# A code table normalised as it leaves PSUM, tile 0 scaled by ScalarE, and the first diagonals shared out anew

### Which function is being tuned?

```python
lora_delta = lora_B @ lora_A * (32.0 / 64.0)
cb = codebook / clip(max(abs(codebook)), 1e-8)
scale = exp(scale_log)
normalized = (weight + lora_delta).reshape(O, I // 128, 128) / scale
thresholds = (cb[:-1] + cb[1:]) * 0.5
idx = searchsorted(thresholds, normalized, side='left')
w_eff = (cb[idx] * scale).reshape(O, I) + lora_delta
x = x + ((x @ w_eff.T) @ dequantised_4bit.T + bias)
x = x + swiglu_ffn(x @ W.T + b + per_sample_lora(x))
```

### Which lines change?

- The codes are spread over the partitions by a matmul with a row of 0.5 instead of 1.0, so that PSUM holds the halved codes. VectorE copies them and works out thresholds and steps unnormalised; the reciprocal of the peak is made beside the tree.
- ScalarE multiplies by that reciprocal as it copies the table from PSUM, in three copies (high part, steps, thresholds).
- Tile 0 is divided by its scale by ScalarE, ahead of the table copies; VectorE divides tile 1 alone. Before, VectorE divided tiles 0 and 1 in one operation.
- Diagonals of jump 0: ScalarE instead of VectorE. Jumps 1, 2, 4: ScalarE; 3, 5: GpSimd. Before: 1, 4, 5 and 2, 3.
- The four copies of the low-rank product (`lora_scaled`) follow ScalarE's loop.
- Fewer warm-up matmuls, and the two matmuls that open the accumulators of tiles 2 and 3 come earlier; the sum of tile 3 comes one comparison later.

```diff
--- before.py
+++ after.py
@@ -25,9 +25,10 @@
 LORA0 = 32.0 / 64.0
 GRP = 32
 WARM_START = 4
-WARM_MORE = 5
-WARM_FILL = 3
+WARM_MORE = 3
+WARM_FILL = 1
 TINY = 1e-8
+LIMIT = 3.4028234663852886e38
 R1 = 16
 LORA1 = 32.0 / 16.0
 SLOTS = 32
@@ -71,10 +72,12 @@
         con = sb("con", [P, C_N], F32)
         ones = sb("ones", [CODES, P], F32)
         codes_in = sb("codes_in", [1, CODES + 1], F32)
-        half = sb("half", [P, CODES], F32)
-        code = sb("code", [P, CODES], F32)
+        halves = sb("halves", [1, P], F32)
+        code = sb("code", [P, CODES + 1], F32)
+        code0 = sb("code0", [P, 1], F32)
         peak = sb("peak", [P, 1], F32)
         rpeak = sb("rpeak", [P, 1], F32)
+        rhalf = sb("rhalf", [P, 1], F32)
         step = sb("step", [P, CODES], F32)
         bound = sb("bound", [P, CODES + 1], F32)
         fresh = sb("fresh", [P, CODES], F32)
@@ -240,11 +243,11 @@
 
             pool.wait_ge(con_in, 16)
             pool.wait_ge(s["jump_read"], 1)
-            fixed_part(2, 0, jump, CODES + 2)
+            fixed_part(3, 0, jump, CODES + 3)
             pool.wait_ge(s["jump_lo_made"], 1)
-            fixed_part(2, 1, jump_lo, 2)
-            fixed_part(3, 0, jump, CODES + 3)
             fixed_part(3, 1, jump_lo, 3)
+            fixed_part(5, 0, jump, CODES + 5)
+            fixed_part(5, 1, jump_lo, 5)
 
             pool.wait_ge(slots_in, 16)
             for b in range(B // 2, B):
@@ -289,6 +292,11 @@
                 act.activation(diag_fixed[:, e, i, :], con[:, C_ID:C_ID + P], ACT.Copy, scale=src[:, col:col + 1]
                                ).then_inc(s["diag_act"], 1)
 
+            def first_part(i, src, col):
+
+                act.activation(diag_fixed[:, 0, i, :], con[:, C_ID:C_ID + P], ACT.Copy, scale=src[:, col:col + 1]
+                               ).then_inc(s["diag_first"], 1)
+
             def lora_scaled(t):
 
                 act.wait_ge(s["q_sum"], t + 1)
@@ -302,29 +310,31 @@
                     ins = act.activation(q[:, t, at], q[:, t, at], ACT.Copy, scale=rscale[:, t * CG + g:t * CG + g + 1])
                 ins.then_inc(s["q_made"], 1)
 
+            act.wait_ge(s["rscale_made"], 1)
+            by_scale(0)
             act.wait_ge(con_in, 16)
             act.wait_ge(s["jump_made"], 1)
-            act.activation(jump[:, :], bank[1][:, 0:2 * CODES], ACT.Copy).then_inc(s["jump_read"], 1)
-            act.activation(jump_hi[:, :], bank[1][:, CODES:2 * CODES], ACT.Copy).then_inc(s["jump_hi_made"], 1)
+            steps = slice(CODES, 2 * CODES)
+            act.activation(jump_hi[:, :], bank[1][:, steps], ACT.Copy, scale=rpeak[:, 0:1]).then_inc(s["jump_hi_made"], 1)
+            act.activation(jump[:, steps], bank[1][:, steps], ACT.Copy, scale=rpeak[:, 0:1]).then_inc(s["jump_read"], 1)
+            act.activation(jump[:, 0:CODES], bank[1][:, 0:CODES], ACT.Copy, scale=rhalf[:, 0:1]
+                           ).then_inc(s["jump_read"], 1)
             act.wait_ge(s["jump_read"], 1)
-            fixed_part(1, 0, jump, CODES + 1)
+            first_part(0, jump, CODES)
             act.wait_ge(s["jump_lo_made"], 1)
-            fixed_part(1, 1, jump_lo, 1)
-            lora_scaled(0)
-            lora_scaled(1)
-            for e in (4, 5):
+            first_part(1, jump_lo, 0)
+            for e in (1, 2, 4):
                 fixed_part(e, 0, jump, CODES + e)
                 fixed_part(e, 1, jump_lo, e)
+            by_scale(2)
+            by_scale(3)
             act.wait_ge(s["pairs_made"], 2)
             more = act.value_load(npairs[0:1, 0:1], min_val=1, max_val=CODES // 2 - 3)
-            act.wait_ge(s["rscale_made"], 1)
-            by_scale(2)
-            by_scale(3)
-            lora_scaled(2)
-            lora_scaled(3)
             with act.Fori(0, more) as j:
                 diagonal(2 * j + 6, 2 * j + 6, 0)
                 diagonal(2 * j + 7, 2 * j + 7, 1)
+            for t in range(KT):
+                lora_scaled(t)
 
             def w2t_high(t):
 
@@ -508,23 +518,19 @@
 
             dve.memset(idle[:, :], 0.0).then_inc(s["idle_set"], 1)
             dve.memset(codes_in[0:1, CODES:CODES + 1], TINY)
+            dve.memset(halves[:, :], 0.5)
             dve.memset(ones[:, :], 1.0).then_inc(s["ones_set"], 1)
-            dve.memset(bound[:, 0:1], -2.0)
-            dve.memset(bound[:, CODES:CODES + 1], 2.0)
+            dve.memset(bound[:, 0:1], -LIMIT)
+            dve.memset(bound[:, CODES:CODES + 1], LIMIT)
             dve.memset(step[:, CODES - 1:CODES], 0.0)
             link(dve.memset(fresh[:, CODES - 1:CODES], 0.0))
 
-            codes = bank[3][:, 0:CODES]
+            halved = code[:, 0:CODES]
             dve.wait_ge(s["codes_made"], 1)
-            link(dve.tensor_reduce(peak[:, :], bank[3][:, 0:CODES + 1], AX_X, ALU.max, apply_absolute_value=True))
-            link(dve.reciprocal(rpeak[:, :], peak[:, :]))
-            half_made = mark(dve.tensor_scalar(half[:, :], codes, rpeak[:, 0:1], 0.5, ALU.mult, ALU.mult))
-            dve.tensor_scalar(code[:, :], codes, rpeak[:, 0:1], None, ALU.mult).then_inc(s["code_read"], 1)
-
-            after(half_made)
-            bound_made = mark(dve.tensor_tensor(bound[:, 1:CODES], half[:, 0:CODES - 1], half[:, 1:CODES], ALU.add))
+            dve.tensor_copy(code[:, :], bank[3][:, 0:CODES + 1]).then_inc(s["code_read"], 1)
             dve.wait_ge(s["code_read"], 1)
-            step_made = mark(dve.tensor_tensor(step[:, 0:CODES - 1], code[:, 1:CODES], code[:, 0:CODES - 1],
+            bound_made = mark(dve.tensor_tensor(bound[:, 1:CODES], halved[:, 0:CODES - 1], halved[:, 1:CODES], ALU.add))
+            step_made = mark(dve.tensor_tensor(step[:, 0:CODES - 1], halved[:, 1:CODES], halved[:, 0:CODES - 1],
                                                ALU.subtract))
             after(bound_made)
 
@@ -533,19 +539,28 @@
             root = bound[:, CODES // 2:CODES // 2 + 1]
             left, right = (bound[:, i:i + 1] for i in (CODES // 4, 3 * CODES // 4))
             dve.tensor_tensor(left, left, root, ALU.min)
-            link(dve.tensor_tensor(right, right, root, ALU.max))
+            sides_made = mark(dve.tensor_tensor(right, right, root, ALU.max))
+            peak_made = mark(dve.tensor_reduce(peak[:, :], code[:, :], AX_X, ALU.max,
+                                               apply_absolute_value=True))
+            after(sides_made)
             d = CODES // 8
             while d:
                 mid = bound[:, d:CODES:2 * d]
                 higher = mark(dve.tensor_tensor(mid, mid, bound[:, 0:CODES - d:2 * d], ALU.max))
                 if d == CODES // 8:
+                    after(peak_made)
+                    rpeak_made = mark(dve.reciprocal(rpeak[:, :], peak[:, :]))
+                elif d == CODES // 16:
+                    after(rpeak_made)
+                    code0_made = mark(dve.tensor_scalar(code0[:, :], halved[:, 0:1], rpeak[:, 0:1], None, ALU.mult))
+                else:
                     dve.wait_ge(s["scale_made"], 1)
                     dve.reciprocal(rscale[:, :], scale[:, :]).then_inc(s["rscale_made"], 1)
-                elif d == CODES // 16:
-                    dve.tensor_scalar(base0[:, :], scale[:, :], code[:, 0:1], None, ALU.mult
-                                      ).then_inc(s["base_made"], 1)
                 after(higher)
-                link(dve.tensor_tensor(mid, mid, bound[:, 2 * d:CODES + 1:2 * d], ALU.min))
+                lower = mark(dve.tensor_tensor(mid, mid, bound[:, 2 * d:CODES + 1:2 * d], ALU.min))
+                if d == CODES // 16:
+                    rhalf_made = mark(dve.tensor_scalar(rhalf[:, :], rpeak[:, :], 0.5, None, ALU.mult))
+                after(lower)
                 d //= 2
 
             def diagonal_sum(col, i, src, mask):
@@ -564,6 +579,7 @@
             diagonal_sum(rank, 0, fresh, C_TRI)
             after(fbound_made)
             picked = mark(diagonal_sum(bound_c, 2, fbound, C_ID))
+            after(rhalf_made)
             count_made = mark(dve.tensor_reduce(peak[:, :], fresh[:, :], AX_X, ALU.add))
             after(picked)
             iota = con[0:CODES, C_IOTA:C_IOTA + CODES]
@@ -579,11 +595,6 @@
                 dve.wait_ge(s["delta_made"], t + 1)
                 return dve.scalar_tensor_tensor(out=q[:, t, :], in0=delta[t][:, :], scalar=LORA0, in1=w0[:, t, :],
                                                 op0=ALU.mult, op1=ALU.add).then_inc(s["q_sum"], 1)
-
-            def first_part(i, src, col):
-
-                dve.tensor_scalar(diag_fixed[:, 0, i, :], con[:, C_ID:C_ID + P], src[:, col:col + 1], None, ALU.mult
-                                  ).then_inc(s["diag_first"], 1)
 
             def levels(high):
 
@@ -620,29 +631,29 @@
                 dve.tensor_scalar(above[:, parity, LOW, :], q[:, LOW, :], jump[:, bass.ds(col, 1)], None,
                                   ALU.is_gt).then_inc(s["above_low"], 1)
                 dve.wait_ge(s["high_used"], e - 5)
```

(49 more changed lines are left out.)

### What did one profiled run look like?

How to read it: one execution, slowest core, us unless ns; L and a number is a source line. 1 busy time by engine, 2 the same in 40 slices (tenths; PEclk the granted TensorE clock), 3 DMA queues, 4 the chain that set the end, 5 groups by cost and what they waited for, 6 DMA issues and landing times.

```text
span 250.2 us, 3436 instructions
## 1 busy us (share of the span) xinstructions
PE 245.2 (98%) x1126; PEld 199.4 (80%) x1126; DVE 117.1 (47%) x226; ACT 108.7 (43%) x207; POOL 21.2 (8%) x31
## 2 busy tenths in 40 slices
PE   7999999999999999999999999999999999999995
PEld 3467688888889888888888888888888888888894
DVE  4989989996413223223332223334522333222255
ACT  2576589743221515433533443443344344334230
POOL 1646464000000000000000000000000000000000
PEclk9999999999999999999999999999999999999999
DMA  6997269940000000000000000000400000000005
GB/s 173 280 350 197 58 179 404 374 130 0 0 3 0 0 0 0 3 0 1 0 0 0 0 0 0 0 0 0 168 4 0 0 0 0 0 0 0 0 0 168
DMA packets 10863, 15.58 MB, mean 62 GB/s; under 512 B 3620, under 2 KB 6692, under 8 KB 10852
## 3 DMA queue, kind: packets, MB, share of 16 engines
q1 hardware_dynamic: 9732, 13.77, 17.2%
q0 software_dynamic: 832, 1.57, 1.9%
q10 hardware_dynamic: 288, 0.11, 0.2%
HBM read 13.35 MB, written 2.10 MB: 62 GB/s over the span
## 4 chain that ended last, share of the span: by engine, by line
PE 94%; DVE 4%; issue 1%; DVEq 0%
PE bank L1014 20%; PE bank L1013 20%; PE bank L1059 9%; PE bank L1057 9%; PE bank L937 8%; PE bank L938 8%; PE bank L939 8%; PE bank L902 3%; PE bank L910 2%; PE bank L954 1%; DVE above L602 1%; PE bank L1045 1%; PE bank L1047 1%; PE bank L1029 1%; PE bank L1028 1%
## 5 line engine op out<-in xcount | busy, mean ns | idle before, releaser
L1013 PE MATMUL bank<-c_hi,gu_w 128*128 128x512 f32 x216 | 84.2, 390 | 0.0
L1014 PE MATMUL bank<-c_lo,gu_w 128*128 128x512 f32 x216 | 84.1, 389 | 0.0
L805 DVE TENSOR_TENSOR h<-gact,bank 128x512 f32<-128x512 f32 x27 | 18.6, 689 | 85.4 <-PE bank L1014 84.4
L1013 PEld LDWEIGHTS bank<-c_hi,gu_w 128*128 128x128 f32 x216 | 40.5, 188 | 8.4
L1014 PEld LDWEIGHTS bank<-c_lo,gu_w 128*128 128x128 f32 x216 | 40.6, 188 | 8.3
L1057 PE MATMUL bank<-h_hi,d_w 128*128 128x512 f32 x104 | 40.5, 390 | 0.0
L1059 PE MATMUL bank<-h_lo,d_w 128*128 128x512 f32 x104 | 40.5, 389 | 0.0
L466 ACT ACTIVATE gact<-bank 128x512 f32<-128x512 f32 x27 | 16.2, 598 | 43.1 <-PE bank L1014 43.1
L472 ACT ACTIVATE h_hi<-h 128x512 fp32r<-128x512 f32 x27 | 17.1, 632 | 40.8 <-DVE h L805 40.8
L809 DVE TENSOR_TENSOR h_lo<-h,h_hi 128x512 fp32r<-128x512 f32 x27 | 18.7, 693 | 9.8 <-ACT h_hi L472 9.8
L1057 PEld LDWEIGHTS bank<-h_hi,d_w 128*128 128x128 f32 x104 | 19.5, 188 | 4.1
(11 more groups left out here) (145 smaller groups left out, 324.4 us busy)
## 6 DMA issues: line engine op xcount, KB each, us to landing
x<-in_x SPq DMA_DIRECT2D x4, 512.0 KB, 11.3
wg_raw<-in_wg SPq DMA_DIRECT2D x1, 1792.0 KB, 7.4
wu_raw<-in_wu SPq DMA_DIRECT2D x1, 1792.0 KB, 14.2
wd_raw<-in_wd SPq DMA_DIRECT2D x1, 1792.0 KB, 14.1
out_t<-x SPq DMA_DIRECT2D x7, 256.0 KB, 2.3
w<-in_w SPq DMA_DIRECT2D x4, 256.0 KB, 4.6
w_raw<-in_w SPq DMA_DIRECT2D x1, 1024.0 KB, 15.1
q<-in_q SPq DMA_DIRECT2D x1, 512.0 KB, 6.5
```

Source lines behind the costliest of these rows:

```text
L805: dve.tensor_tensor(h[:, parity, :], gact[:, parity, :], bank[2 * parity + 1][:, :], ALU.mult).then_inc(s["h_made"], 1)
L1013: pe.matmul(bank[2 * parity + part][:, :], w, c_hi[:, k, tok], start=(k == 0), stop=False)
L1014: mm = pe.matmul(bank[2 * parity + part][:, :], w, c_lo[:, k, tok], start=False, stop=(k == KT - 1))
```

### How fast was the old version?

| what | us |
|---|---|
| median of three runs (lowest to highest) | 251.84 (251.76 to 252.32) |
| profiled execution, its own time | 251.84 |
| its span in the profile | 250.2 |
| PE busy in the span | 245.2 (98%) |
| PEld busy | 199.4 (80%) |
| DVE busy | 117.1 (47%) |
| ACT busy | 108.7 (43%) |
| POOL busy | 21.2 (8%) |

### Did it help?

Change in run time: -0.41%.

The changed kernel took 250.96 us (median of 22 executions), the kernel before 251.91 us in the same runs; the ratio is 0.9959 with a 95% interval of 0.9949 to 0.9970. One of the 22 took 872.43 us and is left out of the ratio. The profiled executions, 251.84 and 250.74 us, are 1.10 us apart.

A forecast was written before the change was run, and what follows sets the result against it. TensorE was taken to bound the kernel, nearly unbroken from the first comparison on, so the gain is an earlier accumulation: 0.95 us at that comparison plus 0.2 us before the loop, 1.15 us, hence 250.7 us, range 250.0 to 251.5.

The forecast's parts named there:

- the front: VectorE, codes to first low-rank sum: a 0.2 us copy replaces peak, reciprocal and product; sum at about 7.1 instead of 7.53.
- tile 3's sum: Before the loop: moving the fourth tile's sum behind one more comparison closes a hole of about 0.2 us.
- ScalarE's path: Before the first comparison: four 0.32 us activations to about 9.1, three table copies to near 9.5; comparison 9.65 instead of 10.60.
- the 1.21 us scaling of two tiles: VectorE before its first comparison: this scaling leaves the path, as do two diagonals; counted within the 0.95 us gain there.
- The way to slower: GpSimd's diagonals, jumps 3 and 5: at 2.26 us each, last ready 18.4, wanted near 15.6; kernel 253.4 us; slower 0.07.
- The size: Whole kernel: 0.95 us at the first comparison plus 0.2 us before the loop, 1.15 us in all, hence 250.7 us.

### Why was the prediction right in direction and size, and where a step was not?

**The main cause.** The kernel became faster because TensorE's accumulation, from which it runs without a wait over 0.5 us to the end, starts earlier: its first matmul on the compared weights is at 10.77 us instead of 11.61, the loop at 16.74 instead of 17.79, and the last sums at 243.39 instead of 244.49. Two parts of about equal size make most of it. One is the chain of small VectorE operations from the codes to the table. With the normalisation put back ahead of the tree alone, all marks of the changed kernel moved by 0.5 us, to the end (last sums 243.88), and the profiled execution took 251.25 us instead of 250.74. The other is VectorE's relief ahead of its first comparison: with tile 0 and jump 0's diagonals both given back to VectorE the first accumulation came at 11.35 and the last sums at 244.00, of which some 0.5 us is due to the edit. The third part is the sum of tile 3 one comparison later: put back alone, it cost 0.24 us at the loop and 0.28 at the end.

Undone apart, the three cost 0.49, 0.61 and 0.28 us at the last sums, more than the 1.10 us of the whole change: what the front is worth depends on the rest. With tile 0 and the diagonals back on VectorE, the first low-rank sum was still 0.53 us earlier than in the kernel before (7.00 against 7.53), but the first comparison only 0.26 (10.34 against 10.60). The matmul that makes the table stands behind the early low-rank product in TensorE's queue, and started only 0.18 us earlier. The first line is of the kernel before, the second of the one with tile 0 and the diagonals back:

```profile
7.63 0.43 PE L881 MATMUL bank<-place,ones 32*128 32x64 f32 x2
...
7.45 0.43 PE L890 MATMUL bank<-place,ones 32*128 32x64 f32 x2
```

The other diagonals, the low-rank copies and the warm-up matmuls were not undone by themselves. At the last sums, what is left of the lead with tile 0 and the diagonals back (0.49 us) is about the 0.26 us at the first comparison and the 0.28 of tile 3's sum together, so no large part is left for them. Fewer warm-up matmuls did let the early low-rank product start at 5.47 us instead of 5.80; what that is worth was not tried.

**The front: right, a little under-sized.** A copy of about 0.2 us in place of peak, reciprocal and product was to bring the first low-rank sum from 7.53 to 7.1 us. The copy took 0.19 us, and the sum started at 6.99. From the bounds to the sum it took 2.88 us, in the kernel before 2.90, so the moved operations cost nothing, where 0.1 us was charged for them.

**ScalarE's path: its end was met because two small misses cancel.** Four activations of 0.32 us and three overlapping copies were to end near 9.5, with the first comparison at 9.65. The activations took 1.28 us as reckoned; the copies, which now read their factor from a tile, took 0.27 to 0.28 us each and started 0.17 us apart, where the old two took 0.22 and 0.19 and started 0.12 apart. They ended at 9.56, and the comparison started at 9.69. The longer copies used up what the front had gained over the forecast, so that the end fits so well is in part luck.

**The step that failed: that the 1.21 us scaling of two tiles had to leave VectorE's path.** The prediction counted the move of tile 0 to ScalarE among the gains. With the scaling of both tiles alone given back to VectorE, the first comparison started at 9.75 instead of 9.69, and the profiled execution took 250.72 us against 250.74. The move shortens VectorE's queue by 0.53 us and lengthens ScalarE's, ahead of the table copies, by 1.28; VectorE then waits 0.30 us for the table. What does bring time is that VectorE no longer has both the diagonals and the scaling of two tiles: with both back, the first accumulation was 0.58 us later, with the diagonals alone back about 0.2 us later.

**Tile 3's sum: right.** 0.2 us were expected at the loop. From first accumulation to loop it took 5.97 us instead of 6.18, and with the sum put back alone 6.20.

**The way to slower did not come.** GpSimd's diagonal of 2.26 us in the kernel before was taken as the danger for jumps 3 and 5. In the changed kernel the four took 1.02 to 1.05 us each, and the last was ready at 13.71, some 2 us before jump 5's matmuls, the last of those that end at 16.67. Its timeline:

```profile
9.60 1.05 POOL L241 TENSOR_SCALAR diag_fixed<-con,jump 128x128 fp32r<-128x128 f32 x1 [7.80 <-ACT jump L320]
10.65 1.02 POOL L241 TENSOR_SCALAR diag_fixed<-con,jump_lo 128x128 fp32r<-128x128 f32 x1
11.65 1.05 POOL L241 TENSOR_SCALAR diag_fixed<-con,jump 128x128 fp32r<-128x128 f32 x1
12.68 1.03 POOL L241 TENSOR_SCALAR diag_fixed<-con,jump_lo 128x128 fp32r<-128x128 f32 x1
```

In three traces a GpSimd diagonal was slow beside the same neighbour, VectorE's multiplication of two tiles by their scales: 2.26 us in the kernel before (multiplication 9.36 to 10.57), 2.07 with tile 0 back on VectorE (8.50 to 9.72), 1.91 with tile 0 and the diagonals back (9.10 to 10.31). In the changed kernel the multiplication of one tile had ended at 9.12, before GpSimd began. The Trainium skill, "GPSIMD Engine Reference", section 1 (Specifications), says that GpSimd shares its SBUF interfaces with VectorE and contends with VectorE's instructions that have two SBUF inputs or run in a two-port mode. The traces agree for the two-input multiplication. It is not the only neighbour that slows GpSimd: in a trace of the kernel with jump 0's diagonals back on VectorE, in which the low-rank factors came late, two diagonals took 1.48 and 1.55 us beside comparisons.

**The size.** 250.7 us was expected and 250.96 measured. The medians are 0.95 us apart. The marks of the changed kernel's trace come closer to the forecast (1.10 us against 1.15), with other terms: 0.95 us was expected at the first comparison, 0.91 came, and 0.84 was left at the first accumulation; 0.2 was expected for tile 3's sum and 0.21 came; and 0.05 us more, which nothing in the sum stood for, came between the loop and the next stage. The median of the changed kernel lies 0.22 us above that trace's 250.74.

### What carries over to other kernels?

Where the busiest engine runs without a gap to the end, look for what sets its first real instruction, and shorten that chain: half a microsecond of small dependent operations, moved out of the chain by linearity (a scale factor applied at the last copy), came through in full at the end. When work is handed from a queue on the path to another one, ask what that other queue owes to the path next: handed work that stands ahead of it may only move the wait, as tile 0 ahead of the table copies did here. Another order was not tried. Undo parts in pairs as well as singly, since two reliefs of one queue can look small apart: here they cost about 0.0 and 0.2 us singly and about 0.5 together.

### What was not expected of the hardware?

The early low-rank product does not take the same time in each execution. In the changed kernel's trace the four matmul instructions of its first two tiles took 1.88 us together; in that trace with the late low-rank factors, where TensorE had waited 0.52 us for them, 3.66 us, or about 0.9 us apiece instead of 0.47. The profile's granted clock reads 1.00 in both stretches, so here only the spacing shows the slower pace. Of the warm-up matmuls of 512 columns ahead of them, those at 4.95 and 5.38 us in the trace with the late factors are 0.43 us apart, the pace of the lower of the two clock levels (512 / 0.43 = 1.2 columns per ns). The Trainium skill, "TensorE: Matmul & The Clock Gate", Part 1, gives 426.7 ns between such matmuls at 1.2 GHz, and says that the number of matmuls at that level varies from run to run. The traces agree with the first figure. For the second they show only that the pace differs between two executions: in the second trace of the same kernel (the diagonals of jump 0 on VectorE) the same four low-rank matmuls took 2.47 us instead of 3.66. Since the first low-rank sum now starts at 6.99 us, this product's end is close to the path. In the changed kernel's trace the two matmuls that the sum needs end at 6.49; in the second trace with jump 0's diagonals on VectorE the sum had to wait 0.46 us for it, and that execution took 251.49 us. How much of the spread of the changed kernel's own executions (250.73 to 251.63 us in 20 of the 22) comes from this was not tried.
